# Turning q and k by DMA transposes from ScalarE's queue instead of on TensorE

**Profile.** One profiled execution on the slowest core, in us unless ns is written; L12 is line 12 of the kernel. 1 busy time (PEld: TensorE's weight loads), 2 busy tenths in 40 slices (PEclk: granted clock), 3 DMA queues, 4 the chain that ended last, 5 costly groups with the idle time before them and its releaser, 6 DMA issues.

```text
span 3255.0 us, 58202 instructions; the slowest of 8 cores (3241.4 to 3255.0 us)
## 1 busy us (share of the span) xinstructions
PE 3150.6 (97%) x19328; PEld 1524.4 (47%) x19328; DVE 1578.2 (48%) x2884; ACT 1198.2 (37%) x2111; POOL 127.3 (4%) x228
## 2 busy tenths in 40 slices
PE   6887999999999999999999999999999999999998
PEld 3333444444444444444444444444444444445453
DVE  3541645536365453644546365453644536355453
ACT  3431533424243242533425344242433425334241
POOL 1110000000000000000000000000000000000000
PEclk9898999999999999999999999999999999999999
DMA  9999655465554745546455554645546455454443
GB/s 221 213 210 251 189 159 185 136 197 176 163 173 139 230 140 175 198 139 200 139 194 179 165 175 139 223 144 181 191 128 216 139 180 186 140 177 138 157 161 94
DMA packets 193725, 564.82 MB, mean 174 GB/s; under 512 B 21152, under 2 KB 21152, under 8 KB 176544
## 3 DMA queue, kind: packets, MB, share of 16 engines
q1 hardware_dynamic: 158624, 441.55, 43.4%
q0 software_dynamic: 34816, 119.55, 13.8%
HBM read 527.47 MB, written 60.82 MB: 181 GB/s over the span
## 4 chain that ended last, share of the span: by engine, by line
PE 92%; DMA 7%; issue 0%; DVE 0%; ACT 0%; POOL 0%; DVEq 0%; POOLq 0%; ACTq 0%; SPq 0%
PE psB L288 40%; PE psA L256 19%; PE psB L383 10%; PE psA L383 9%; PE psA L359 7%; PE psA L314 2%; PE psA L333 2%; PE psA L270 2%; DMA WGU<-wg 2%; DMA HID<-wk 1%; DMA WD<-wd 1%; DMA WA<-wq 1%; PE psA L344 1%; PE psB L238 1%; DMA wgT_s<-WGU 1%
## 5 line engine op out<-in xcount | busy, mean ns | idle before, releaser
L288 PE MATMUL psB<-XN,WGU 128*128 128x512 bf16 x6144 | 1391.2, 380 | 14.8 <-DMA WGU<-wg 14.6
L288 PEld LDWEIGHTS psB<-XN,WGU 128*128 128x128 bf16 x6144 | 582.9, 98 | 687.6 <-issue 18.0
L256 PE MATMUL psA<-WA,XN 128*128 128x512 bf16 x2944 | 649.8, 382 | 26.0 <-DMA WA<-wq 15.7
L665 DVE SCALAR_TENSOR_TENSOR HID<-TH,psB 128x512 bf16<-128x512 f32 x384 | 264.1, 688 | 579.3 <-ACT TH L500 573.2
L256 PEld LDWEIGHTS psA<-WA,XN 128*128 128x128 bf16 x2944 | 288.0, 98 | 382.6 <-issue 46.3
L500 ACT ACTIVATE TH<-psB 128x512 f32<-128x512 f32 x384 | 232.1, 604 | 601.7 <-PE psB L288 601.3
L656 DVE TENSOR_TENSOR HID<-psB,HID 128x512 bf16<-128x512 f32 x384 | 264.8, 689 | 219.3 <-PE psB L288 204.6
L513 ACT ACTIVATE PT<-psA 128x512 bf16<-128x512 f32 x496 | 256.0, 603 | 95.0 <-PE psA L314 94.8
L383 PE MATMUL psA<-WD,HID 128*128 128x512 bf16 x1024 | 230.1, 381 | 13.9 <-DMA WD<-wd 10.9
L459 ACT ACTIVATE SQ<-psA 128x512 f32<-128x512 f32 x256 | 152.2, 595 | 235.0 <-PE psA L256 209.8
L359 PE MATMUL psA<-WA,AOF 128*128 128x512 bf16 x1024 | 231.4, 379 | 0.0
(11 more groups left out here) (57 smaller groups left out, 1993.1 us busy)
## 6 DMA issues: line engine op xcount, KB each, us to landing
WGU<-wgT_s SPq DMA_DIRECT2D x360, 256.0 KB, 2.8
WGU<-wuT_s SPq DMA_DIRECT2D x360, 256.0 KB, 2.7
WD<-wdT_s SPq DMA_DIRECT2D x90, 512.0 KB, 5.7
WA<-wdT_s SPq DMA_DIRECT2D x90, 512.0 KB, 4.9
out<-XE POOLq DMA_DIRECT2D x128, 256.0 KB, 4.0
WA<-wqT_s SPq DMA_DIRECT2D x30, 1024.0 KB, 5.6
XE<-x POOLq DMA_DIRECT2D x15, 2048.0 KB, 13.8
WA<-woT_s SPq DMA_DIRECT2D x30, 1024.0 KB, 5.1
```

Of the source, the lines that this page charges most:

```text
L256: i = t.matmul(bank(tc), XN[g % 2][:, 512 * dc + 128 * tc:512 * dc + 128 * tc + 128], w[:, 512 * dc:512 * dc + 512], start=(dc == 0), stop ...
L288: i = t.matmul(bank(b), w[:, 128 * dc:128 * dc + 128], XN[g % 2][:, 512 * dc:512 * dc + 512], start=(dc == 0), stop=(dc == DCN - 1))
L665: v.scalar_tensor_tensor(hid, TH[:, o:o + 512], 1.0, bank(4 + hc % 2), ALU.add, ALU.mult).then_inc(gt_done, 1)
```

**Timings so far.**

| | before |
|---|---|
| median time | 3261.14 us (3256.88 to 3265.83, 3 runs) |
| profiled execution: time / span of its slowest core | 3256.86 us / 3255.0 us |
| TensorE (PE) matmul busy | 3150.6 us, 97% |
| VectorE (DVE) busy | 1578.2 us, 48% |
| ScalarE (ACT) busy | 1198.2 us, 37% |
| DMA on SyncE's queue, share of 16 engines' span | 43.4% |
| mean DMA traffic | 174 GB/s |

**Computes.**

```python
xn = layernorm(x)                            # x: 32 x 2048 x 1024
q, k, v = heads(xn @ Wq.T), heads(xn @ Wk.T), heads(xn @ Wv.T)   # 16 heads of 64
q, k = l2norm(q), l2norm(k)
# position i sees positions i to i+127; alibi slopes
attn = softmax(q @ k.T + bias)
s = concat_heads(attn @ v) @ Wo.T
h = silu(xn @ wg.T) * (xn @ wu.T)            # 3072 wide, weights int / 127
g = silu(h @ wd.T)
out = x + s * g
```

**Change tried.** The transposes of q and k on TensorE and their evictions by ScalarE are gone. In their place ScalarE's program issues four DMA transposes for each of q and k, 128 rows x 1024 columns each, SBUF to SBUF, right behind the norms. The waits for the transposes now name the DMA semaphore `kt_ld`; VectorE's writes to TM wait until all four of a set have landed. The fills around the old transposes are merged: four halves behind q and four behind k, instead of 3 + 2 and 3 + 2, and those behind q stand behind its DMA transposes in ScalarE's order. The normed input and the attention output are transposed on TensorE as before.

```diff
-AFTER_Q, AFTER_QT, AFTER_K, AFTER_KT = 3, 2, 3, 2
+AFTER_Q, AFTER_K = 4, 4
...
 # TensorE
-            def qk_transpose(kind, g):
-                for tc in range(TCN):
-                    t.wait_ge(nrm_done, nu_n(kind, g, 1, tc) + 1)
-                    take(tc)
-                    bc = bank(tc).bitcast(BF16)
-                    for ec in range(DCN):
-                        i = t.transpose(bc[:, 128 * ec:128 * ec + 128],
-                                        TM[:, 1024 * tc + 128 * ec:1024 * tc + 128 * ec + 128],
-                                        IDT[:, :])
-                    i.then_inc(kt_done, 1)
-                    holder[tc] = (kt_ev, kt_n(kind, g, tc) + 1)
...
-                        t.wait_ge(kt_ev, kt_n("q", g, 3) + 1)
+                        t.wait_ge(kt_ld, 16 * (kt_n("q", g, 3) + 1))
...
                 fill(AFTER_Q)
-                qk_transpose("q", g)
-                fill(AFTER_QT)
                 if g < LAST:
                     project("k", g + 1, 0)
                     project("k", g + 1, 1)
-                    fill(AFTER_K)
-                    qk_transpose("k", g + 1)
-                    fill(AFTER_KT)
+                fill(AFTER_K)
...
 # ScalarE
-            def qk_evict(kind, g):
+            def qk_transpose(kind, g):
+
                 dst = QF if kind == "q" else KF[g % 2]
+                if kind == "q" and g > 0:
+                    a.wait_ge(qk_done, QK_END[g - 1])
                 for tc in range(TCN):
-                    a.wait_ge(kt_done, kt_n(kind, g, tc) + 1)
...
+                    a.wait_ge(nrm_done, nu_n(kind, g, 1, tc) + 1)
+                    a.dma_start_transpose(dst[:, :].rearrange("p (ec t) -> p ec t", ec=DCN)
+                                          [:, :, 128 * tc:128 * tc + 128],
+                                          TM[:, 1024 * tc:1024 * tc + 1024]).then_inc(kt_ld, 16)
...
                 norms("q", g)
+                qk_transpose("q", g)
                 fill(AFTER_Q)
-                qk_evict("q", g)
-                fill(AFTER_QT)
                 if g < LAST:
                     norms("k", g + 1)
-                    fill(AFTER_K)
-                    qk_evict("k", g + 1)
-                    fill(AFTER_KT)
+                    qk_transpose("k", g + 1)
+                fill(AFTER_K)
...
 # VectorE: norms (k, then q of tile 0), attention output
-                            v.wait_ge(kt_done, kt_n("q", g - 1, tc) + 1)
+                            v.wait_ge(kt_ld, 16 * (kt_n("q", g - 1, 3) + 1))
...
-                            v.wait_ge(kt_done, kt_n("k", 0, tc) + 1)
+                            v.wait_ge(kt_ld, 16 * (kt_n("k", 0, 3) + 1))
...
-                    v.wait_ge(kt_done, kt_n("k", g + 1, qb) + 1)
+                    v.wait_ge(kt_ld, 16 * (kt_n("k", g + 1, 3) + 1))
```

More of the change, by code:

```diff
@@ L204, in build_nc @@
         x1_ld, xe0_ld = mk("x1_ld"), mk("xe0_ld")
+        kt_ld = mk("kt_ld")
         out_st = mk("out_st")
-        xt_done, pj_done, kt_done = mk("xt_done"), mk("pj_done"), mk("kt_done")
+        xt_done, pj_done = mk("xt_done"), mk("pj_done")
         qk_done, av_done, at_done = mk("qk_done"), mk("av_done"), mk("at_done")
         wo_done, ga_done, up_done, dn_done = mk("wo_done"), mk("ga_done"), mk("up_done"), mk("dn_done")
-        ln_rt, xn_ev, sq_done, rt_done, kt_ev, v_ev = (mk("ln_rt"), mk("xn_ev"), mk("sq_done"),
-                                                       mk("rt_done"), mk("kt_ev"), mk("v_ev"))
+        ln_rt, xn_ev, sq_done, rt_done, v_ev = (mk("ln_rt"), mk("xn_ev"), mk("sq_done"),
+                                                mk("rt_done"), mk("v_ev"))
         ex_done, ao_ev, s_ev, th_done, yt_done = (mk("ex_done"), mk("ao_ev"), mk("s_ev"),
@@ L304, in attend @@
                     if ci == 0 and qb == 0:
-                        t.wait_ge(kt_ev, kt_n("q", g, 3) + 1)
+                        t.wait_ge(kt_ld, 16 * (kt_n("q", g, 3) + 1))
                     if kc == TCN:
-                        t.wait_ge(kt_ev, kt_n("k", g + 1, 3) + 1)
+                        t.wait_ge(kt_ld, 16 * (kt_n("k", g + 1, 3) + 1))
                     for b in range(4):
@@ L399, in pe_program @@
             project("k", 0, 1)
-            qk_transpose("k", 0)
             for g in range(NTILES):
@@ L547, in act_program @@
             norms("k", 0)
-            qk_evict("k", 0)
+            qk_transpose("k", 0)
             for g in range(NTILES):
@@ L689, in attend @@
                 if g < LAST:
-                    v.wait_ge(kt_done, kt_n("k", g + 1, qb) + 1)
+                    v.wait_ge(kt_ld, 16 * (kt_n("k", g + 1, 3) + 1))
                 else:
-                    v.wait_ge(kt_done, kt_n("q", g, qb) + 1)
+                    v.wait_ge(kt_ld, 16 * (kt_n("q", g, 3) + 1))
                 for par in range(2):
@@ L868, in sp_program @@
                 load_wa("o", g, 0)
-                refill(AFTER_Q + AFTER_QT)
+                refill(AFTER_Q)
                 if g < LAST:
@@ L872, in sp_program @@
                 load_wa("o", g, 1)
-                refill(AFTER_K + AFTER_KT)
+                refill(AFTER_K)
                 for j in range(4):
                     load_wd(g, j)
-                refill(HALVES - (AFTER_Q + AFTER_QT) - (AFTER_K + AFTER_KT) - 4)
+                refill(HALVES - (AFTER_Q) - (AFTER_K) - 4)
                 if g < LAST - 1:
```

**Forecast.** TensorE, 92% of the chain of waits, was taken as the bound. 11.3 us of waits lost for 3.9 us gained made 7.4 us in each of 15 tiles, 111 us in all: 3372 us, range 3195 to 3540.

**After the run.** The changed kernel is slower: it took 3502.75, 3520.70 and 3538.02 us, 1.08 times the kernel before (95% interval 1.0771 to 1.0829). Some runs of every kernel here, four of seven of the changed one (median of the seven 3603.98 us), had a die at a lower clock and took longer, and the times given leave them out. The profiled execution took 3502.75 us, its span is 3500.9 us: 245.9 us more than the 3255.0 us of before.

What follows compares the result with a forecast made beforehand.

Steps and rivals of the forecast that it cites:

- What bounds the kernel, and what is saved: TensorE, 92% of the chain of waits, sheds 1,024 transposes: 3.9 us in each of 16 row tiles, 62 us, all on the path.
- The place of the waits: TensorE stalls about 6.7 us for k's late squares, then 4.6 us after the first scores for late tanh: 11.3 us.
- The hold of an issue: Each DMA transpose holds ScalarE's queue 2.8 us, a plain 256 KB landing; four of q hold it 11.2 us.
- The other way that the prediction gave: On ScalarE's queue: issue little over 0.32 us, four land within 10 us, 62 us kept, 3199 us; chance of faster 0.30.
- The step that failed: what a wait costs: TensorE's waits in each tile were counted as idle time alone, 11.3 us, with nothing for slower work after them.
- The step left out: the first tile: Start of the kernel: the sum took 7.4 us in each of 15 tiles, with no term of its own for the start.
- The rival that the landing is late: VectorE's write of k awaits all four q pieces; forecast inside ScalarE's delay, later a rival cause (13 to 25 us); no chance given.

**Why the direction was right and the size wrong.**

The prediction was 3372 us, 111 us more than before, in a range of 3195 to 3540 us. Measured were 3503 to 3538 us; the profiled execution took 246 us more than that of before. The prediction's sum was 11.3 us of waits for 3.9 us of saved work, 7.4 us in each of 15 tiles.

**The main cause.** The change is slower because ScalarE's instructions run in order and a DMA issue holds its queue: four transposes of 128 x 1024 hold it 13 us for q and 7 us for k in a middle tile, and 46 us for the first k set. The tanh and the squares behind them come late, TensorE's banks are not freed, and it waits: 157 us for norms that are late, 78 us for late tanh and 42 us for late evictions of v. With the same transposes issued from SyncE's queue from the second tile on, the kernel took 3260 to 3266 us instead of 3503 to 3538; with the first three sets on TensorE as well, 3209 to 3213 us, against 3261 us of the kernel before.

**What bounds the kernel, and what is saved: right.** The prediction said that TensorE is the bound and that 3.9 us of transposes a tile, 62 us in all, lie on the path. With no transpose on ScalarE's queue a tile took 192.7 us instead of 196.2: 3.5 of the 3.9 us came out.

**The place of the waits: right.** It put them ahead of k's second projection half (late squares) and behind the first scores (late tanh). The trace of a middle tile has both there: 9.82 us for VectorE's write of the norms and 4.30 us for its product with the tanh, against 6.7 and 4.6 us forecast. That the second number is so close is luck: the k set ahead of it held ScalarE 7.02 us and not the 11.2 us of the forecast.

**The hold of an issue: near as an average, wrong as one number.** 2.8 us for each of eight issues, taken from the landing of a plain 256 KB load, gave 22.4 us a tile; 12.97 + 7.02 = 20.0 us were measured. That the sum is close is luck too, since the hold is not a property of the transfer alone. With the weight loads cut to narrow strips an issue held 1.3 us, and both sets 5.5 us. With the loads in full the q set, which shares the DMA engines with loads of 1 MB, took more than twice that. So the hold and the wait of q were undersized (9.82 us of wait against 6.7) and the hold of k oversized. The other way that the prediction gave, an issue little longer than 0.32 us and the whole gain kept, did not come: the shortest issue took 1.23 us.

The Trainium skill, "Advanced Engine Details and Errata", section X-Bar Transpose (TRN2), says that transpose DMAs on this chip are as fast as regular ones. The runs do not quite bear it out: the turned pieces of q landed in 10.1 us, plain copies of the same bytes in 8.5 us, and the packets of all pieces took 6.7% of a span of 3500.9 us against 4.9% of 3347.0 us. The issue differed more: the plain copies held the queue 8.6 us for q and 4.2 us for k in a middle tile, and that kernel took 3349 and 3367 us.

**The step that failed: what a wait costs.** The sum counted the idle time and nothing after it. Behind 30 of the 31 waits for norms and tanh TensorE's granted clock was 0.50, the lower of its two levels, when it went on or right after: 32 matmuls that had taken 7.07 us took 9.99 us. TensorE's busy time came out at 3151.4 us although 62 us of transposes had gone (3150.6 before). With no DMA transpose on ScalarE's queue the later tiles ran at a granted clock of 1.00, and TensorE was busy 191.8 us a tile where the changed kernel needs 195.5. This term, 3.8 us a tile and about 57 us over the run, stood at nothing in the sum and cancelled the whole gain.

**The step left out: the first tile.** The sum had 15 like tiles and no start. There the casts of the weights and their stores keep the DMA engines busy (at a share of 1.07 between 60 and 106 us, as the profile counts it), one issue held ScalarE 32.5 us, and TensorE waited 41.9 us for the evictions of v. With the first three sets on TensorE the first tile ended at 331 us again instead of 370 us.

Together, for the 246 us between the two spans (worked out from the ends of the tiles): 40 us in the first tile, 14 x 13.9 = 195 us in the next, 10.5 us in the last. Of the 13.9 us, 13.7 are more idle time of TensorE (11.3 us were forecast); the 3.5 us gained and the 3.8 us of low clock cancel. So of the 135 us that the sum lacked, about 57 are the low clock, 40 the first tile, and most of the rest the undersized wait for q.

**The rival that the landing is late: not what ended the waits.** VectorE may not write k's norms before all pieces of q have landed, but this landing ended its idle time only three times in the changed kernel, 4.0 us in all. With the narrowed loads q landed in 3.5 us (median), sooner than from SyncE's queue with the loads in full (4.6 us), and still a tile cost 198.2 us on ScalarE's queue against 192.7 us on SyncE's. But the landing was close behind: in the middle tile the last piece of q landed at 1659.9 us and VectorE wrote the first of k's norms at 1663.1 us. How much of this wait would stay if ScalarE alone were free and q landed as late, no run shows.

The Trainium skill, "DMA: Bandwidth & Descriptors", section Rules for kernel authors, says that spreading DMAs over issuing engines brings no bandwidth and only saves the sequencer's issue time. Here that issue time was what counted: about 258 us between ScalarE's and SyncE's queue (medians 3520.7 and 3262.8 us). The landings differed too, 10.1 against 4.6 us for q; what part of that is the order behind the loads in one queue was not tried.

**What to carry to other kernels.**

Ask of every DMA issue which engine's queue it stands in, what stands behind it in order, and how busy the DMA engines are at that moment; price the hold there, not by the transfer alone. Issue from a queue whose next instructions can wait, here SyncE's: with the transposes ahead of its loads TensorE stood idle 0.9 us in a later tile, as before. When a change makes TensorE wait, add the slower matmuls after the wait to the sum, and price the start of the kernel by itself.

**What the runs showed of the hardware.**

- An issue of a 128 x 1024 two-byte DMA transpose held its queue at least 1.23 us, ScalarE's and SyncE's alike; a plain SBUF to SBUF copy of the same bytes in 256 B pieces at least 0.60 us.
- The hold of a transpose on ScalarE's queue grows with the traffic of others: 1.3 us (median) with narrowed weight loads, 3.3 us for q with the whole loads, up to 32.5 us beside the weight casts. The issuing engine stands still for it: ScalarE idled 13.03 us over four issues of q.
- From SyncE's queue, where the loads issued after them stand behind the transposes, the median hold was 1.29 us for q although the weights were loaded in full.
